# Graph network with four normalised layers, last pass: order of the two products on TensorE, four buffers of residual sums, the small operations of a pair of steps moved into its odd step, the exponential issued behind the rows

## Chip, cores, metric

The kernel runs on one core of a Trainium2 chip. The metric is the device time of one execution in microseconds (us); lower is better.

## The reference, cut to what matters

Four graph layers follow each other on 50,000 nodes of 256 numbers with 25,000 edges; each adds its result to x and normalises the row. The change lies in the second half of the last layer, a graph attention with 4 heads:

```python
h = (x @ W.T).reshape(N, H, C)                  # made by an earlier pass, kept in memory
e = leaky_relu(a_s[src] + a_d[dst])             # edges, and one loop per node
p = exp(e - m[dst])                             # m: largest e of the node
denom = segment_sum(p, dst)
alpha = p / (denom[dst] + 1e-16)
out = segment_sum(alpha[:, :, None] * h[src], dst)
out = elu(out + bias) + x
x = layernorm(x + out)                          # so 2 x + elu(...)
```

An earlier pass has summed the edges of each node into a table (sum of weighted rows, sum of weights, largest e). The last pass has to bring in the loop of the node itself, divide, apply elu, add twice x, normalise and write the result.

## The kernel before, in words

The kernel is a row of phases with a barrier between them; the last is `last_pass` (line 1669). It goes over the nodes in NS = 98 steps of 512 nodes (128 partitions, J = 4 nodes each). Every engine has its own program, written out by hand with semaphores: `l_sync`, `l_scalar`, `l_gpsimd`, `l_vector`, `l_tensor`. An engine works strictly through its list; `run_beats` calls `body(k)` for each step and makes a loop of four steps in the middle. `k.plus(3)` is the step three later, `k.slot(2)` is 0 in an even and 1 in an odd step. Two neighbouring steps (an even one and the odd one after it) form a pair; the small operations on weights are done once for a pair.

What one step k is, in the order of the data:

- SyncE loads the table (`tt`, L1739), the node's own h (`ht`, L1724) and x (`xt`, L1718), four buffers each; the first two are loaded as soon as GpSimd has used the old content (semaphores `oS`, `oh`), x as soon as the sum `rr` is made (`r`).
- VectorE, once for a pair: `factors` (L1851 to L1859: logit of the loop, leaky relu, maximum, two differences `dd`); ScalarE takes their exponential `ww` (`exps`, L1772); VectorE `shares` (L1865 to L1872: product, sum, reciprocal, and the shares `cc`).
- GpSimd `shared(k)` (L1819, two large products, one after the other): `oh` = own h times its shares, then `oS` = table sum times its shares.
- TensorE adds the two by multiplying each with an identity matrix into two banks of PSUM (L1761, four matmuls, shown as eight passes).
- ScalarE `relu_exp(k)`: relu (L1778) and exponential (L1780) of that sum into `ex`; VectorE joins them to elu in PSUM (L1882), and makes `rr` = 2 x + elu (L1886).
- VectorE takes mean and variance of `rr` (L1890 statistics, L1894 aggregation into `mv`), and the negative mean `neg` (L1897).
- GpSimd `rstd(k)`: L1825 adds epsilon, L1828 takes the power -1/2, L1831 multiplies it with `neg` into `nm`.
- ScalarE `normed(k)` (L1787, four operations): the normalised rows `y`; `store` (L1792) sends them off.

What sets the order around the change: VectorE does step k (elu, `rr`, statistics, aggregation, `neg`) and then, in an even k, `factors` of the pair k+4, and in an odd k, `shares` of the pair k+3. ScalarE's body k is: in an odd k `exps` of the pair k+3, then `relu_exp(k+1)`, `store(k-2)`, `normed(k-1)`. GpSimd's body k is `rstd(k)`, then `shared(k+3)`, so that the products of a later step stand behind L1831 of this one. `rr` has two buffers, so L1886 of step k waits for `normed(k-2)`.

Of the kernel before, what the change touches and what calls it, by code (L numbers as in the profile page):

```python
# [57 lines left out]
def beat(s, period):  # L58
    return Beat(s, s % period, s // period, period)
# [21 lines left out]
def gnn_program(nc, x, src, dst, ea256, ea64,  # L81
# [8 lines left out]
    N, D = x.shape  # L90
# [49 lines left out]
    def live(k, total):  # L140
        return not (k.known() and k.s >= total)

    ctx = ExitStack()
    with ctx:
# [1528 lines left out]
        def last_pass(xin, xout, H):  # L1673
# [91 lines left out]

            def l_scalar(act):
                def exps(k):

                    p = k.turn(2)
                    act.wait_ge(r["d"], 2 * (p + 1))  # L1770
                    wait(act, r["cc"], p)
                    act.activation(ww, dd, ACT.Exp).then_inc(r["w"], 1)  # L1772

                def relu_exp(k):
                    b = k.slot(2)
                    act.wait_ge(r["o"], k.s + 1)
                    wait(act, r["elu"], k.s + 2 * Z - 1)
                    act.activation(ex[:, b, :, :], banks(k), ACT.Relu, scale=-1.0).then_inc(r["mn"], 1)  # L1778
                    act.wait_ge(r["mn"], k.s + Z + 1)
                    act.activation(ex[:, b, :, :], ex[:, b, :, :], ACT.Exp, scale=-1.0).then_inc(r["ex"], 1)  # L1780

                def normed(k):
                    b = k.slot(2)
                    act.wait_ge(r["nm"], k.s + ZP + 1)
                    act.wait_ge(n_w[k.slot(NB)], 16 * k.turn(NB) + 48 * USES[k.slot(NB)])
                    for j in range(J):
                        act.activation(y[:, k.slot(NB), j, :], rr[:, b, j, :], ACT.Identity, bias=nm[:, b, j:j + 1], scale=rsd[:, b, j:j + 1]).then_inc(r["y"], 1)  # L1787
# [51 lines left out]
                run_beats(pool, NS, body, NB)  # L1839

            def l_vector(v):
                def factors(k):

                    p = k.turn(2)
                    c0 = 6 * p
# [4 lines left out]
                    M = pair_cols(tt, k, MC)  # L1850
                    v.tensor_tensor(out=l1, in0=pair_cols(ht, k, D), in1=pair_cols(ht, k, D + H), op=ALU.add).then_inc(r["small"], 1)  # L1851
                    v.wait_ge(r["small"], c0 + 1)
                    v.scalar_tensor_tensor(out=es, in0=l1, scalar=SLOPE, in1=l1, op0=ALU.mult, op1=ALU.max).then_inc(r["small"], 1)
                    v.wait_ge(r["small"], c0 + 2)
                    v.tensor_tensor(out=top, in0=M, in1=es, op=ALU.max).then_inc(r["small"], 1)  # L1855
                    v.wait_ge(r["small"], c0 + 3)
                    wait(v, r["w"], p)
                    v.tensor_tensor(out=dd[:, 0, :, :], in0=M, in1=top, op=ALU.subtract).then_inc(r["d"], 1)
                    v.tensor_tensor(out=dd[:, 1, :, :], in0=es, in1=top, op=ALU.subtract).then_inc(r["d"], 1)  # L1859

                def shares(k):
                    p = k.turn(2)
                    c0 = 6 * p
                    v.wait_ge(r["w"], p + 1)
                    v.tensor_tensor(out=t1, in0=pair_cols(tt, k, SC), in1=ww[:, 0, :, :], op=ALU.mult).then_inc(r["small"], 1)  # L1865
                    v.wait_ge(r["small"], c0 + 4)
                    v.scalar_tensor_tensor(out=den, in0=t1, scalar=1e-16, in1=ww[:, 1, :, :], op0=ALU.add, op1=ALU.add).then_inc(r["small"], 1)
                    v.wait_ge(r["small"], c0 + 5)
                    v.reciprocal(den, den).then_inc(r["small"], 1)  # L1869
                    v.wait_ge(r["small"], c0 + 6)  # L1870
                    wait(v, r["oS"], k.s - 2)
                    v.tensor_tensor(out=cc[:, k.slot(NB) // 2, :, :, :].rearrange("p i j h -> p i (j h)"), in0=ww.rearrange("p i j h -> p i (j h)"),  # L1872
                                    in1=den.rearrange("p (a j) h -> p a (j h)", a=1).to_broadcast([P, 2, 2 * J * H]), op=ALU.mult).then_inc(r["cc"], 1)

                for s in (0, 2):
                    factors(beat(s, NB))
                    shares(beat(s, NB))

                def body(k):
                    b = k.slot(2)  # L1880
                    v.wait_ge(r["ex"], k.s + Z + 1)
                    v.scalar_tensor_tensor(out=banks(k), in0=ex[:, b, :, :], scalar=-1.0, in1=banks(k), op0=ALU.add, op1=ALU.max).then_inc(r["elu"], 1)  # L1882
                    v.wait_ge(r["elu"], k.s + 2 * Z + 1)
                    v.wait_ge(n_x[k.slot(NB)], 16 * (k.turn(NB) + 2 * USES[k.slot(NB)] + 1))
                    wait(v, r["y"], J * (k.s + Z - 1))
                    v.scalar_tensor_tensor(out=rr[:, b, :, :], in0=xt[:, k.slot(NB), :, :], scalar=2.0, in1=banks(k), op0=ALU.mult, op1=ALU.add).then_inc(r["r"], 1)  # L1886
                    v.wait_ge(r["r"], k.s + Z + 1)
                    wait(v, r["mv"], J * (k.s + Z))
                    for j in range(J):
                        v.bn_stats(st[:, j, :], rr[:, b, j, :]).then_inc(r["st"], 1)  # L1890
# [11 lines left out]
                run_beats(v, NS, body, NB)  # L1902
            return l_sync, l_scalar, l_gpsimd, l_vector, l_tensor


# [58 lines left out]
```

## Time and profile before

| what | value |
|---|---|
| median of 3 runs (5603.62 to 5611.01) | 5607.14 us |
| the profiled execution: its own time | 5607.39 us |
| its span, first to last instruction | 5605.7 us |
| busy in the span: PE, VectorE, ScalarE, GpSimd | 75%, 66%, 35%, 65% |
| mean granted TensorE clock in the span | 0.877 |

The busy shares belong to many stages with different limits; the last pass is the stretch from 4982.3 us (first product on GpSimd) to the end. In timelines each row is: start in us, duration in us, engine, line, operation, output and input, count, and in brackets the idle time before it and what ended it. PE is TensorE, DVE VectorE, ACT ScalarE, POOL GpSimd.

### The profile page before, as it was taken

To read this page: it belongs to the slowest core of one execution; us is meant where nothing else is said; L and a number is where in the kernel's file an instruction comes from. 1 tells how busy PE (TensorE), PEld (TensorE's weight loads), DVE (VectorE), ACT (ScalarE), POOL (GpSimd) and SP (SyncE) were. 2 spreads that over 40 slices of the span, in tenths; PEclk is the share of its full clock that TensorE was granted. 3 is DMA by queue.
4 is the path that set the end of the run, shared out by engine and by line. 5 is a ranking of instruction groups with operands and counts; after the bars stand their busy time and mean duration, and the time that the engine had idled before them with its cause. 6 is when DMAs were issued, how large, how long until landed. Compare 5 with 4: busy or idle time off the path is not lost. (4 is left out here: it accounts for less than half of the span.)

```text
span 5605.7 us, 69994 instructions
## 1 busy us (share of the span) xinstructions
PE 4198.1 (75%) x16758; PEld 2833.2 (51%) x16758; DVE 3703.2 (66%) x10203; ACT 1961.7 (35%) x3345; POOL 3623.0 (65%) x3319
## 2 busy tenths in 40 slices
PE   2277679999999999999999977766788500036666
PEld 1155445556666666666666667665666400012222
DVE  2155456666666666666666567777888765568887
ACT  0011135532222222222222222226777400026666
POOL 7488644443555555655555567775778777778887
PEclk6688889999999999999999988887998855569988
DMA  9988789985433333333333244438999733359997
GB/s 376 292 156 153 149 266 366 365 317 188 144 128 123 119 119 126 126 117 119 117 124 124 73 138 140 135 130 280 335 335 336 253 95 94 95 181 354 350 347 274
DMA packets 497174, 1129.62 MB, mean 202 GB/s; under 512 B 164006, under 2 KB 246906, under 8 KB 497030
## 3 DMA queue, kind: packets, MB, share of 16 engines
q1 hardware_dynamic: 331530, 866.20, 44.4%
q0 software_dynamic: 113184, 174.84, 12.9%
q10 hardware_dynamic: 52316, 87.06, 4.5%
q8 instruction: 41, 0.67, 0.1%
q14 instruction: 103, 0.84, 0.0%
HBM read 627.40 MB, written 543.83 MB: 209 GB/s over the span
## 5 line engine op out<-in xcount | busy, mean ns | idle before, releaser
L1067 PE MATMUL psum<-W2b,arena 128*128 128x256 f32 x3136 | 725.2, 379 | 0.0
L799 DVE TENSOR_SCALAR arena<-arena 128x256 f32<-128x256 f32 x784 | 462.8, 651 | 366.3 <-POOL arena L794 361.7
L1048 PE MATMUL psum<-arena,W1b 128*128 128x512 f32 x1568 | 699.1, 599 | 0.0
L1067 PEld LDWEIGHTS psum<-W2b,arena 128*128 128x128 f32 x3136 | 573.1, 190 | 66.3 <-issue 0.5
L1761 PE MATMUL psum<-arena,ident 128*128 128x512 f32 x784 | 416.8, 682 | 203.8 <-POOL arena L1819 201.4
L959 ACT ACTIVATE arena<-psum,hbias 128x512 f32<-128x512 f32 x392 | 269.4, 687 | 822.6 <-PE psum L1048 822.6
L1048 PEld LDWEIGHTS psum<-arena,W1b 128*128 128x128 f32 x1568 | 289.8, 190 | 402.8 <-issue 402.8
L1192 POOL DMA_INDIRECT tab<-arena,IDX x392 | 405.1, 1033 | 122.7 <-issue 89.5
L1610 POOL DMA_INDIRECT ad_d<-arena,FE x392 | 397.7, 1015 | 131.6 <-issue 118.6
L790 POOL TENSOR_TENSOR arena<-arena,lneps 128x4 f32<-128x4 f32 x196 | 41.6, 212 | 672.0 <-DVE arena L786 671.2
L917 POOL DMA_INDIRECT xd_d<-arena,FE x360 | 378.2, 1050 | 99.9 <-issue 97.1
L440 POOL DMA_INDIRECT tab<-arena x196 | 311.2, 1588 | 164.8 <-DMA tab<-zero 65.3
L1555 PE MATMUL psum<-Wg,arena 128*128 128x264 f32 x1568 | 405.5, 416 | 9.7 <-DVE arena L1629 9.7
L1251 PE MATMUL psum<-ident,arena 128*128 128x128 f32 x24 | 5.6, 418 | 523.1 <-DVE arena L1419 512.1
L1761 PEld LDWEIGHTS psum<-arena,ident 128*128 128x128 f32 x784 | 161.2, 216 | 458.6 <-issue 410.4
L1819 POOL TENSOR_TENSOR arena<-arena 128x1024 f32<-128x1024 f32 x196 | 368.3, 1900 | 10.9 <-DVE arena L1872 7.8
L1024 PE MATMUL psum<-W2a,arena 128*128 128x256 f32 x1568 | 357.2, 381 | 9.0 <-ACT arena L945 9.0
L1555 PEld LDWEIGHTS psum<-Wg,arena 128*128 128x128 f32 x1568 | 318.5, 209 | 71.1 <-DVE arena L1629 11.4
L752 PE MATMUL psum<-arena,W1a 128*128 128x512 f32 x784 | 354.1, 595 | 0.0
L702 POOL DMA_INDIRECT fe_d<-EID,FIRST x196 | 198.9, 1015 | 236.5 <-ACT arena L727 199.8
L1024 PEld LDWEIGHTS psum<-W2a,arena 128*128 128x128 f32 x1568 | 299.6, 191 | 92.3 <-issue 54.0
L577 PE MATMUL psum<-arena,NEG 128*128 128x324 f32 x500 | 169.3, 502 | 233.1 <-ACT arena L388 190.5
(256 smaller groups left out, 9302.7 us busy)
## 6 DMA issues: line engine op xcount, KB each, us to landing
arena<-tab SPq DMA_DIRECT2D x194, 544.0 KB
arena<-x_d SPq DMA_DIRECT2D x202, 512.0 KB, 6.5
arena<-in_x SPq DMA_DIRECT2D x194, 512.0 KB, 5.1
x_d<-arena SPq DMA_DIRECT2D x194, 512.0 KB, 2.9
tab<-zero SPq DMA_DIRECT2D x11, 5832.0 KB, 54.8
tab<-blank SPq DMA_DIRECT2D x97, 544.0 KB
h_d<-arena SPq DMA_DIRECT2D x97, 528.0 KB, 4.5
arena<-h_d SPq DMA_DIRECT2D x97, 528.0 KB, 6.4
```

The costliest lines, as they stand in the source:

```text
L440: pool.indirect_dma_start(out=tab0[:, :], out_offset=bass.IndirectOffsetOnAxis(ap=sidx[:, s, j:j + 1], axis=0), in_=comb[:, s % NC, j, :], ...
L752: last = pe.matmul(psum[:, 4 + 2 * b + g, :], W1a[:, f, g * P:(g + 1) * P], hT[:, b, f, :], start=(f == 0), stop=(f == FH - 1))
L799: v.tensor_scalar(y[:, j, :], r[:, j, :], self.mv[:, j, 0:1], self.rs[:, j:j + 1], ALU.subtract, ALU.mult).then_inc(self.s["y"], 1)
L917: pool.indirect_dma_start(out=xd_d[:, :], out_offset=bass.IndirectOffsetOnAxis(ap=FE[:, s * J + j:s * J + j + 1], axis=0), in_=x2[:, s % 2 ...
L1024: last = pe.matmul(outA(j), p3y[:, f, j * P:(j + 1) * P], W2a[:, f, :], start=(f == 0), stop=(f == FH - 1))
L1048: last = pe.matmul(psum[:, HB[c], :], W1b[:, f, c * P:(c + 1) * P], x1T[:, f, :], start=False, stop=(f == FH - 1))
L1067: last = pe.matmul(outB(j), hid[:, c, j * P:(j + 1) * P], W2b[:, c, :], start=(c == 0), stop=(c == KH - 1))
L1192: pool.indirect_dma_start(out=tab[:, :], out_offset=bass.IndirectOffsetOnAxis(ap=IDX[:, 2, c:c + 1], axis=0), in_=fin[:, s % NG, j, :], in ...
L1555: last = pe.matmul(psum[:, 2 + j, 0:HW], xT[:, k.slot(2), f, j * P:(j + 1) * P], Wg[3][:, f, :], start=(f == 0), stop=(f == FH - 1))
L1610: pool.indirect_dma_start(out=ad_d[:, :], out_offset=bass.IndirectOffsetOnAxis(ap=FE[:, c:c + 1], axis=0), in_=hs[:, k.slot(NB), j, D + H3 ...
L1761: last = pe.matmul(psum[:, b + i, :], ident[:, :], a[:, k.slot(2), 2 * i:2 * i + 2, :].rearrange("p j d -> p (j d)"), start=(n == 0), stop ...
L1819: pool.tensor_tensor(out=a[:, b, :, :].rearrange("p j (h c) -> p j h c", h=H), in0=t[:, k.slot(NB), :, 0:D].rearrange("p j (h c) -> p j h ...
```

## The change

Five edits in the last pass, nothing else:

1. TensorE: first both matmuls of `oh` (own h), as soon as `oh` is there, then both of `oS`. Before, it waited for both and went bank by bank.
2. `rr` has four buffers; L1886 (now L1903) waits for `normed(k-4)`.
3. VectorE: `neg` of step k-1 is made in step k, behind elu.
4. VectorE: `factors` and `shares` are cut in seven pieces, and all of them for pair k+3 stand in the odd step k: `heads` behind elu and `neg`, `slopes` behind `rr`, `maxima` and `below` behind the statistics (`below` where the even step has a small memset), `sums`, `totals` and `shares` behind the aggregation.
5. ScalarE: `exps` of the pair k+3 comes at the end of the odd body, behind `relu_exp(k+1)` and `normed(k-1)`.

```diff
-            rr = take([2, J, D])
+            rr = take([NB, J, D])
...
-                    pe.wait_ge(r["oS"], k.s + 1)
-                    pe.wait_ge(r["oh"], k.s + 1)
                     wait(pe, r["r"], k.s + Z - NB + 1)
-                    for i in range(2):
-                        for n, a in enumerate((oh, oS)):
+                    for n, (a, made) in enumerate(((oh, "oh"), (oS, "oS"))):
+                        pe.wait_ge(r[made], k.s + 1)
+                        for i in range(2):
...
                 def body(k):
-                    if k.slot(2) == 1 and live(k.plus(3), NS):
-                        exps(k.plus(3))
                     if live(k.plus(1), NS):
                         relu_exp(k.plus(1))
...
                         normed(k.plus(-1))
+                    if k.slot(2) == 1 and live(k.plus(3), NS):
+                        exps(k.plus(3))
...
+                def heads(k):
                     for n in (k, k.plus(1)):
                         b = n.slot(NB)
                         v.wait_ge(gd[b], 16 * (n.turn(NB) + GD[b] + 1))
...
+                    v.tensor_tensor(out=l1, in0=pair_cols(ht, k, D), in1=pair_cols(ht, k, D + H), op=ALU.add).then_inc(r["small"], 1)
+
+                def slopes(k):
+                    v.wait_ge(r["small"], 6 * k.turn(2) + 1)
...
+                def maxima(k):
+                    for n in (k, k.plus(1)):
+                        b = n.slot(NB)
                         v.wait_ge(n_t[b], 16 * (n.turn(NB) + 2 * USES[b] + 1))
...
+                def sums(k):
+                    v.wait_ge(r["w"], k.turn(2) + 1)
+                    v.tensor_tensor(out=t1, in0=pair_cols(tt, k, SC), in1=ww[:, 0, :, :], op=ALU.mult).then_inc(r["small"], 1)
...
+                def negated(k):
+                    b = k.slot(2)
+                    v.wait_ge(r["mv"], J * (k.s + Z + 1))
+                    wait(v, r["nm"], k.s + ZP - 1)
+                    v.tensor_scalar(neg[:, b, :], mv[:, b, :, 0], -1.0, None, ALU.mult).then_inc(r["neg"], 1)
...
                 def body(k):
-                    b = k.slot(2)
+                    b, b4 = k.slot(2), k.slot(NB)
+                    odd = b == 1 and live(k.plus(3), NS)
                     v.wait_ge(r["ex"], k.s + Z + 1)
                     v.scalar_tensor_tensor(out=banks(k), in0=ex[:, b, :, :], scalar=-1.0, in1=banks(k), op0=ALU.add, op1=ALU.max).then_inc(r["elu"], 1)
+                    if not (k.known() and k.s == 0):
+                        negated(k.plus(-1))
+                    if odd:
+                        heads(k.plus(3))
...
-                    wait(v, r["y"], J * (k.s + Z - 1))
-                    v.scalar_tensor_tensor(out=rr[:, b, :, :], in0=xt[:, k.slot(NB), :, :], scalar=2.0, in1=banks(k), op0=ALU.mult, op1=ALU.add).then_inc(r["r"], 1)
+                    wait(v, r["y"], J * (k.s + Z - NB + 1))
+                    v.scalar_tensor_tensor(out=rr[:, b4, :, :], in0=xt[:, b4, :, :], scalar=2.0, in1=banks(k), op0=ALU.mult, op1=ALU.add).then_inc(r["r"], 1)
+                    if odd:
+                        slopes(k.plus(3))
...
+                    if odd:
+                        maxima(k.plus(3))
+                    v.wait_ge(r["ve"], k.s + ZP - 1)
                     v.wait_ge(r["st"], J * (k.s + Z + 1))
-                    v.memset(gap, 0.0)
+                    if odd:
+                        below(k.plus(3))
+                    else:
+                        v.memset(gap, 0.0)
...
-                    v.wait_ge(r["mv"], J * (k.s + Z + 1))
-                    wait(v, r["nm"], k.s + ZP - 1)
-                    v.tensor_scalar(neg[:, b, :], mv[:, b, :, 0], -1.0, None, ALU.mult).then_inc(r["neg"], 1)
-                    if b == 0 and live(k.plus(4), NS):
-                        factors(k.plus(4))
-                    elif b == 1 and live(k.plus(3), NS):
-                        shares(k.plus(3))
+                    if odd:
+                        for part in (sums, totals, shares):
+                            part(k.plus(3))
```

The two places where the order counts, first on VectorE in an odd step of the last pass. Before (in the brackets are the semaphores that a row waits for: `n_ex` is `ex` from ScalarE, `n3_w` the exponential `ww`, `n_y` the rows of `normed`, `rows_in`, `table_in` and `g_d` the loads, `n3_oS` GpSimd's product; the rest is VectorE's own, and `n_nm` and `n_ve` come from GpSimd's `rstd`):

```order
L1882 SCALAR_TENSOR_TENSOR psum<-arena,psum 128x1024 [waits n_ex]
L1886 SCALAR_TENSOR_TENSOR arena<-arena,psum 128x1024 [waits n_y,rows_in1,n_elu]
L1890 BN_STATS arena<-arena 128x6 [waits n_mv,n_r]
L1890 BN_STATS arena<-arena 128x6 x3
L1892 MEMSET arena 128x2 [waits n_st]
L1894 BN_AGGR arena<-arena 128x2 x4
L1897 TENSOR_SCALAR arena<-arena 128x4 [waits n_nm,n_mv]
L1865 TENSOR_TENSOR arena<-arena 128x32 [waits n3_w]
L1867 SCALAR_TENSOR_TENSOR arena<-arena 128x32 [waits n3_small]
L1869 RECIPROCAL arena<-arena 128x32 [waits n3_small]
L1872 TENSOR_TENSOR arena<-arena 128x64 [waits n3_oS,n3_small]
L1882 SCALAR_TENSOR_TENSOR psum<-arena,psum 128x1024 [waits n_ex]
```

The same odd step now, up to the wait for the exponential:

```order
L1895 SCALAR_TENSOR_TENSOR psum<-arena,psum 128x1024 [waits n_ex]
L1885 TENSOR_SCALAR arena<-arena 128x4 [waits n_nm,n_mv]
L1845 TENSOR_TENSOR arena<-arena 128x32 [waits g_d1,g_d0]
L1903 SCALAR_TENSOR_TENSOR arena<-arena,psum 128x1024 [waits n_y,rows_in1,n_elu]
L1849 SCALAR_TENSOR_TENSOR arena<-arena 128x32 [waits n3_small]
L1909 BN_STATS arena<-arena 128x6 [waits n_mv,n_r]
L1909 BN_STATS arena<-arena 128x6 x3
L1856 TENSOR_TENSOR arena<-arena 128x32 [waits n3_small,table_in1,table_in0]
L1862 TENSOR_TENSOR arena<-arena 128x32 [waits n3_small,n3_w,n_st,n_ve]
L1863 TENSOR_TENSOR arena<-arena 128x32
L1919 BN_AGGR arena<-arena 128x2 x4
L1867 TENSOR_TENSOR arena<-arena 128x32 [waits n3_w]
```

What moved: `neg` (L1897) stood behind its own step's aggregation and is now L1885 behind the next step's elu; the five operations of `factors`, which stood at the end of the even step, are now L1845, L1849, L1856, L1862 and L1863 between the large operations of the odd step; L1867, `sums`, waits in the same step for the exponential of what L1863 has just made.

Then ScalarE in an odd step. Before (`n3_d` are VectorE's differences, `n3_o` TensorE's sum, `n_nm` GpSimd's L1831):

```order
L1772 ACTIVATE arena<-arena 128x64 [waits n3_cc,n3_d]
L1778 ACTIVATE arena<-psum 128x1024 [waits n_elu,n3_o]
L1780 ACTIVATE arena<-arena 128x1024 [waits n_mn]
L1792 DMA out_x<-arena 128x1024 [waits n_y]
L1787 ACTIVATE arena<-arena 128x256 [waits rows_out2,n_nm]
L1787 ACTIVATE arena<-arena 128x256 x3
```

And now:

```order
L1777 ACTIVATE arena<-psum 128x1024 [waits n_elu,n3_o]
L1779 ACTIVATE arena<-arena 128x1024 [waits n_mn]
L1791 DMA out_x<-arena 128x1024 [waits n_y]
L1786 ACTIVATE arena<-arena 128x256 [waits rows_out2,n_nm]
L1786 ACTIVATE arena<-arena 128x256 x3
L1771 ACTIVATE arena<-arena 128x64 [waits n3_cc,n3_d]
```

What moved: the pair's exponential (L1772, now L1771) stood first and stands last, behind relu, exponential and rows.

## Rows read from the trace of the kernel before

**Rows 1.** Busy time of each engine in one stretch of 100 us, columns as named:

```profile
core 0: us, PE busy (x) PEld busy (x) DVE busy (x) ACT busy (x) POOL busy (x), PEclk, DMA share, GB/s
5100.00:5200.00 100.00, 63.85 (x132) 24.89 (x132) 87.41 (x278) 70.53 (x113) 86.05 (x84) 0.97 0.99 359
```

**Rows 2.** Line L1882 (elu): duration ns min/median/max, first and last start:

```profile
L1882 DVE SCALAR_TENSOR_TENSOR psum<-arena,psum x98: 1215/1224/1230, 4995.0 to 5590.8; 128x1024 f32<-128x1024 f32 x98
```

**Rows 3.** The chain of work that ended last, 5203 to 5235 us:

```profile
5204.36 1.03 ACT arena L1778
...
5223.55 5.41 PE psum L1761 x8
...
5229.06 1.03 ACT arena L1778
```

**Rows 4.** Who waited for whom in the last pass: total us, times, longest:

```profile
DVE arena L1886 <- ACT arena L1787: 16.8, 24, 0.8
```

**Rows 5.** Timeline of VectorE, 5211 to 5226 us:

```profile
5211.37 0.28 DVE L1894 BATCH_NORM_AGGREGATE arena<-arena 128x2 f32<-128x6 f32 x3
5211.78 0.17 DVE L1897 TENSOR_SCALAR arena<-arena 128x4 f32<-128x4 f32 x1
...
5213.33 1.23 DVE L1882 SCALAR_TENSOR_TENSOR psum<-arena,psum 128x1024 f32<-128x1024 f32 x1 [0.27 <-issue]
5214.78 1.22 DVE L1886 SCALAR_TENSOR_TENSOR arena<-arena,psum 128x1024 f32<-128x1024 f32 x1 [0.23 <-DVE psum L1882]
...
5217.68 0.28 DVE L1894 BATCH_NORM_AGGREGATE arena<-arena 128x2 f32<-128x6 f32 x3
...
5223.94 0.19 DVE L1865 TENSOR_TENSOR arena<-arena 128x32 f32<-128x32 f32 x1
...
5225.01 1.22 DVE L1882 SCALAR_TENSOR_TENSOR psum<-arena,psum 128x1024 f32<-128x1024 f32 x1
```

**Rows 6.** Timeline of GpSimd, 5211 to 5217 us:

```profile
5211.73 0.20 POOL L1825 TENSOR_TENSOR arena<-arena,lneps 128x4 f32<-128x4 f32 x1 [1.57 <-DVE arena L1894]
...
5213.09 0.20 POOL L1831 TENSOR_TENSOR arena<-arena 128x4 f32<-128x4 f32 x1
5213.25 3.76 POOL L1819 TENSOR_TENSOR arena<-arena 128x1024 f32<-128x1024 f32 x2
```

**Rows 7.** Timeline of TensorE: a quick batch, and batches after long idle times:

```profile
5004.81 9.20 PE L1761 MATMUL psum<-arena,ident 128*128 128x512 f32 x16 [4.38 <-POOL arena L1819]
...
5023.08 5.22 PE L1761 MATMUL psum<-arena,ident 128*128 128x512 f32 x8 [3.63 <-POOL arena L1819]
...
5217.14 3.69 PE L1761 MATMUL psum<-arena,ident 128*128 128x512 f32 x8 [1.46 <-POOL arena L1819]
...
5241.84 10.20 PE L1761 MATMUL psum<-arena,ident 128*128 128x512 f32 x16 [3.15 <-POOL arena L1819]
```

**Rows 8.** Timeline of TensorE's weight loads, one before each pass:

```profile
5219.39 0.19 PEld L1761 LDWEIGHTS psum<-arena,ident 128*128 128x128 f32 x1 [0.24 <-issue]
5219.82 0.19 PEld L1761 LDWEIGHTS psum<-arena,ident 128*128 128x128 f32 x1 [0.24 <-issue]
```

**Rows 9.** Timeline of ScalarE, 5217 to 5225 us:

```profile
5217.81 2.06 ACT L1787 ACTIVATE arena<-arena 128x256 f32<-128x256 f32 x4
5219.78 0.24 ACT L1772 ACTIVATE arena<-arena 128x64 f32<-128x64 f32 x1
5220.95 1.02 ACT L1778 ACTIVATE arena<-psum 128x1024 f32<-128x1024 f32 x1 [0.93 <-PE psum L1761]
...
5222.97 2.06 ACT L1787 ACTIVATE arena<-arena 128x256 f32<-128x256 f32 x4
```

**Rows 10.** Timeline of all engines, 4989 to 4991 us, VectorE waiting for the exponential:

```profile
4989.99 0.26 ACT L1772 ACTIVATE arena<-arena 128x64 f32<-128x64 f32 x1 [8.90 <-DVE arena L1859]
4990.28 0.19 DVE L1865 TENSOR_TENSOR arena<-arena 128x32 f32<-128x32 f32 x1 [0.32 <-ACT arena L1772]
```

**Rows 11.** Timelines of GpSimd and VectorE, 5453 to 5458 us:

```profile
5453.52 3.77 POOL L1819 TENSOR_TENSOR arena<-arena 128x1024 f32<-128x1024 f32 x2
...
5453.71 1.77 DVE L1853 SCALAR_TENSOR_TENSOR arena<-arena 128x32 f32<-128x32 f32 x1
```

More of the change, by code:

```diff
@@ L1786, in normed @@
                     for j in range(J):
-                        act.activation(y[:, k.slot(NB), j, :], rr[:, b, j, :], ACT.Identity, bias=nm[:, b, j:j + 1], scale=rsd[:, b, j:j + 1]).then_inc(r["y"], 1)
+                        act.activation(y[:, k.slot(NB), j, :], rr[:, k.slot(NB), j, :], ACT.Identity, bias=nm[:, b, j:j + 1], scale=rsd[:, b, j:j + 1]).then_inc(r["y"], 1)
                 def store(k):
@@ L1841, in l_vector @@
             def l_vector(v):
-                def factors(k):
-                    p = k.turn(2)
-                    c0 = 6 * p
+                def heads(k):
                     for n in (k, k.plus(1)):
@@ L1848, in factors @@
                         v.wait_ge(gd[b], 16 * (n.turn(NB) + GD[b] + 1))
-                        v.wait_ge(n_t[b], 16 * (n.turn(NB) + 2 * USES[b] + 1))
[L1850 to L1853, printed above, removed]
@@ L1854, in factors @@
-                    v.wait_ge(r["small"], c0 + 2)
-                    v.tensor_tensor(out=top, in0=M, in1=es, op=ALU.max).then_inc(r["small"], 1)
-                    v.wait_ge(r["small"], c0 + 3)
+                    v.tensor_tensor(out=l1, in0=pair_cols(ht, k, D), in1=pair_cols(ht, k, D + H), op=ALU.add).then_inc(r["small"], 1)
+                def slopes(k):
+                    v.wait_ge(r["small"], 6 * k.turn(2) + 1)
+                    v.scalar_tensor_tensor(out=es, in0=l1, scalar=SLOPE, in1=l1, op0=ALU.mult, op1=ALU.max).then_inc(r["small"], 1)
@@ L1857, in factors, with below @@
+                def maxima(k):
+                    for n in (k, k.plus(1)):
+                        b = n.slot(NB)
+                        v.wait_ge(n_t[b], 16 * (n.turn(NB) + 2 * USES[b] + 1))
+                    v.wait_ge(r["small"], 6 * k.turn(2) + 2)
+                    v.tensor_tensor(out=top, in0=pair_cols(tt, k, MC), in1=es, op=ALU.max).then_inc(r["small"], 1)
+                def below(k):
+                    p = k.turn(2)
+                    v.wait_ge(r["small"], 6 * p + 3)
                     wait(v, r["w"], p)
-                    v.tensor_tensor(out=dd[:, 0, :, :], in0=M, in1=top, op=ALU.subtract).then_inc(r["d"], 1)
+                    v.tensor_tensor(out=dd[:, 0, :, :], in0=pair_cols(tt, k, MC), in1=top, op=ALU.subtract).then_inc(r["d"], 1)
@@ L1859, in factors @@
                     v.tensor_tensor(out=dd[:, 1, :, :], in0=es, in1=top, op=ALU.subtract).then_inc(r["d"], 1)
-                def shares(k):
[L1862 to L1868, printed above, removed]
+                def sums(k):
+                    v.wait_ge(r["w"], k.turn(2) + 1)
+                    v.tensor_tensor(out=t1, in0=pair_cols(tt, k, SC), in1=ww[:, 0, :, :], op=ALU.mult).then_inc(r["small"], 1)
@@ L1869, in shares, with totals @@
+                def totals(k):
+                    v.wait_ge(r["small"], 6 * k.turn(2) + 4)
+                    v.scalar_tensor_tensor(out=den, in0=t1, scalar=1e-16, in1=ww[:, 1, :, :], op0=ALU.add, op1=ALU.add).then_inc(r["small"], 1)
+                def shares(k):
+                    v.wait_ge(r["small"], 6 * k.turn(2) + 5)
                     v.reciprocal(den, den).then_inc(r["small"], 1)
-                    v.wait_ge(r["small"], c0 + 6)
+                    v.wait_ge(r["small"], 6 * k.turn(2) + 6)
@@ L1873, in shares @@
                                     in1=den.rearrange("p (a j) h -> p a (j h)", a=1).to_broadcast([P, 2, 2 * J * H]), op=ALU.mult).then_inc(r["cc"], 1)
+                def negated(k):
[3 more added lines that the diff above has]
+                    v.tensor_scalar(neg[:, b, :], mv[:, b, :, 0], -1.0, None, ALU.mult).then_inc(r["neg"], 1)
                 for s in (0, 2):
-                    factors(beat(s, NB))
-                    shares(beat(s, NB))
+                    for part in (heads, slopes, maxima, below, sums, totals, shares):
+                        part(beat(s, NB))
                 def body(k):
-                    b = k.slot(2)
+                    b, b4 = k.slot(2), k.slot(NB)
+                    odd = b == 1 and live(k.plus(3), NS)
                     v.wait_ge(r["ex"], k.s + Z + 1)
                     v.scalar_tensor_tensor(out=banks(k), in0=ex[:, b, :, :], scalar=-1.0, in1=banks(k), op0=ALU.add, op1=ALU.max).then_inc(r["elu"], 1)
+                    if not (k.known() and k.s == 0):
+                        negated(k.plus(-1))
+                    if odd:
+                        heads(k.plus(3))
                     v.wait_ge(r["elu"], k.s + 2 * Z + 1)
-                    v.wait_ge(n_x[k.slot(NB)], 16 * (k.turn(NB) + 2 * USES[k.slot(NB)] + 1))
-                    wait(v, r["y"], J * (k.s + Z - 1))
-                    v.scalar_tensor_tensor(out=rr[:, b, :, :], in0=xt[:, k.slot(NB), :, :], scalar=2.0, in1=banks(k), op0=ALU.mult, op1=ALU.add).then_inc(r["r"], 1)
+                    v.wait_ge(n_x[b4], 16 * (k.turn(NB) + 2 * USES[b4] + 1))
+                    wait(v, r["y"], J * (k.s + Z - NB + 1))
+                    v.scalar_tensor_tensor(out=rr[:, b4, :, :], in0=xt[:, b4, :, :], scalar=2.0, in1=banks(k), op0=ALU.mult, op1=ALU.add).then_inc(r["r"], 1)
+                    if odd:
+                        slopes(k.plus(3))
                     v.wait_ge(r["r"], k.s + Z + 1)
@@ L1889, in body @@
                     for j in range(J):
-                        v.bn_stats(st[:, j, :], rr[:, b, j, :]).then_inc(r["st"], 1)
+                        v.bn_stats(st[:, j, :], rr[:, b4, j, :]).then_inc(r["st"], 1)
+                    if odd:
+                        maxima(k.plus(3))
+                    v.wait_ge(r["ve"], k.s + ZP - 1)
                     v.wait_ge(r["st"], J * (k.s + Z + 1))
-                    v.memset(gap, 0.0)
+                    if odd:
+                        below(k.plus(3))
+                    else:
+                        v.memset(gap, 0.0)
                     for j in range(J):
                         v.bn_aggr(mv[:, b, j, :], st[:, j, :]).then_inc(r["mv"], 1)
-                    v.wait_ge(r["mv"], J * (k.s + Z + 1))
-                    wait(v, r["nm"], k.s + ZP - 1)
-                    v.tensor_scalar(neg[:, b, :], mv[:, b, :, 0], -1.0, None, ALU.mult).then_inc(r["neg"], 1)
-                    if b == 0 and live(k.plus(4), NS):
-                        factors(k.plus(4))
-                    elif b == 1 and live(k.plus(3), NS):
-                        shares(k.plus(3))
+                    if odd:
+                        for part in (sums, totals, shares):
+                            part(k.plus(3))
                 run_beats(v, NS, body, NB)
+                negated(beat(NS - 1, NB))
             return l_sync, l_scalar, l_gpsimd, l_vector, l_tensor
```

## The prediction

> **What bounds the last pass now.** First the stretch itself. Between the first and the last elu lie 97 steps in 595.8 us [rows 2], 6.14 us a step, 12.28 a pair. Then the busy times of a calm stretch [rows 1]: 132 matmul passes, eight a step, are 16.5 steps in 100 us, and the DMA engines are busy 0.99 of it at 359 GB/s. So the transfers alone need 99/16.5 = 6.0 us a step, and no reordering can gain much more than 0.14 us a step. GpSimd at 86 and VectorE at 87 of 100 us are close behind. Then the chain [rows 3]: from relu (L1778) at 5204.36 to relu at 5229.06 are four steps, 24.70 us, and the chain goes round through ScalarE, VectorE, GpSimd's products, a TensorE batch of 5.41 us and back. This is a ring of three steps (products of step k+3 follow the mean and variance of step k), and the change is aimed at it. What to see: transfers, two engines and the ring all lie within some 13% of one another, so a gain is capped, while a new wait costs its full length.
>
> **Part by part.** *Heads' product first.* A quick batch takes 3.69 us [rows 7] with 0.43 from pass to pass [rows 8]; with the first four passes done while GpSimd makes the second product, 3.69 - 4 x 0.43 = 1.97 us stay behind that product: 1.72 less in the ring. *Four buffers.* L1886 waited 16.8 us in all for the rows of L1787 [rows 4]; this wait goes. By themselves these two would bring the pair to the transfers' 12.0 us, not lower.
>
> *Negative mean behind the next elu.* GpSimd's L1831 waits for it, and queued behind L1831 are both products of a step three later, and behind those TensorE and ScalarE. Before, L1897 ran while GpSimd was still at its power (L1825 at 5211.73, L1831 at 5213.09 [rows 6]; L1897 done at 5211.95 [rows 5]), so it cost nothing. Now GpSimd, once early, stands until VectorE has got through a whole elu of the next step.
>
> *Small operations in the odd step, exponential behind rows.* `sums` in odd step k waits for an exponential that ScalarE takes up only after relu and exponential of step k+1 and the rows of step k-1. Relu of k+1 waits for TensorE, that for GpSimd's products of k+1, these for L1831 of step k-2, and that for the negative mean made behind the elu of step k-1. And elu of step k+1 stands behind `sums` and `shares`. So from the elu of one even step to that of the next there is a closed ring, once round per pair. Counted from the end of elu in even step k-1:
>
> - negative mean 0.17 [rows 5]; to GpSimd 0.08 (aggregation ends 5211.65, L1825 starts 5211.73 [rows 5, 6]); L1831 to product 0.16, two products 3.76 [rows 6]: 4.17
> - to TensorE 0.13, four passes behind the second product 1.97, to relu 0.12 [rows 6 to 9]: 6.39
> - relu start to rows start 2.02, rows to exponential 1.97 [rows 9], exponential to `sums` 0.29 [rows 10]: 10.67
> - `sums` to next elu 1.07 (5223.94 to 5225.01), half of the 0.27 that the loop's jump costs in every second odd step 0.14, elu 1.22 [rows 5]: 13.10
>
> So even with TensorE at its upper clock a pair takes 13.10 us instead of 12.28.
>
> *The clock in this ring.* TensorE ends the odd step's batch at about 11.6 on this count and takes up the next even one at 13.10 + 2.4 = 15.5: 3.9 us idle, in front of the very batch that is in the ring. In the timeline of the pass before, the nine batches with the longest idle ahead of them (3.09 us and more) were all slow: 5.22 us or more for eight passes against 3.69, and 9.20 to 10.20 for sixteen (the first and the longest of the nine [rows 7]), which at the upper level would be 16 x 0.43 + 0.26 = 7.14. Of the others 19 of 67 were slow. The granted clock, 0.97 in the calm stretch [rows 1], is then at its lower level, half, for part of the batch. The extra is 1.53 (5.22) to 3.06 us (10.20); 0.16 of it is hidden, as four quick passes (1.72) take less than one product (1.88). I take 1.8, near the lower end, because the usual slow batch is 5.41 [rows 3], 1.72 more than a quick one. A pair then takes 13.10 + 1.8 = 14.9.
>
> *VectorE's own way round* is shorter but not by much. Even step, elu end to next elu end: 5217.96 - 5214.56 = 3.40, plus 1.22: 4.62 [rows 5]. GpSimd, after its products (4.17), needs 0.07 + 1.36 + 0.16 to its next ones [rows 6], which run from 5.76 to 7.64 and 9.52. `slopes` comes up at 4.62 + 0.23 + 1.22 = 6.07, in the first product, and `maxima` at about 9.1 (7.64 and some 1.5 for the statistics), in the second. At 5453.71 such an operation took 1.77 us instead of 0.19, with a product of GpSimd starting at 5453.52 [rows 11]: it sat until that product, the first of two in 3.77 us, had ended. So `slopes` waits 1.57 and `maxima` 0.4. The differences are then done at about 10.0, the exponential could start at 10.1, and the pair would close at 12.8. The ring through ScalarE (exponential at 10.38, or 12.2 at the lower clock) is later. That stall is therefore hidden in the forecast; if the ring were not there, it would be the price. The Trainium skill (SBUF — State Buffer, "Who interferes with whom") has this as a rule: a VectorE instruction with two SBUF inputs and a GpSimd instruction that reads SBUF exclude each other for a whole instruction, and whichever comes first goes first. The rule speaks against spreading such small operations among GpSimd's products; the trace agrees on the side shown, 1.77 us against 0.19. By the rule VectorE's way round is the 12.8 above, without it some 2 us less.
>
> *Loads and stores* keep their order on SyncE and ScalarE. They follow GpSimd's products and the sums of VectorE, so they are issued later with the rest; at 14.9 a pair the engines would be busy 12.0/14.9 = 0.8, and nothing waits for them. A pair's tables are needed later than before.
>
> **Sum.** The first pair has its products made ahead, and the last three steps have no small operations: five steps as before, 5 x 6.14 = 30.7 us. The 46 pairs between: 46 x 14.9 = 685.4. Together 716.1 against 595.8: 120.3 us more. The profiled execution took 5607.4 us, 0.3 from the median of the runs: 5607.4 + 120.3 = 5728 us. What a measurement of this kernel can tell from no change is about 0.2%, 11 us.
>
> **Rivals.**
> - *TensorE stays at the upper clock.* Then the ring is 13.10: 46 x 13.10 + 30.7 = 633.3, 37.5 more, 5645 us. For it: with the heads' product first TensorE starts sooner. Against: nine of nine slow after such idle. It decides if the even batches run like the quick one in [rows 7]. Chance 0.15.
> - *The clock costs all of the largest extra in every pair:* 13.10 + 3.06 - 0.16 = 16.0, 46 x 16.0 + 30.7 = 766.7, 170.9 more, 5778 us. It is the upper end of the forecast's own case; beyond it 0.05.
> - *Faster: the old ring shortened, no new one.* If ScalarE reached the pair's exponential before `sums` asks for it (that is, if relu of k+1 came some 3 us earlier than I count), the pair would fall to what the transfers take, 12.0: 97 x (6.14 - 6.0) = 14 us less, 5593 us. For it: old ring and chain [rows 3] do lose 1.72 us and a wait. Against: every link above is the order of an engine's own list or a semaphore, and VectorE's stalls alone would hold the pair at 12.8, which is 46 x 12.8 + 30.7 = 619.5, 24 us more. Chance 0.05.
> - *No change:* VectorE's way round without its stalls is some 2 us shorter than 12.8, and with a ring near 12.3 gains and losses would cancel. Chance 0.03.
>
> The forecast's own case has 0.72. The range reaches from the upper clock, less 7 us because the 13.10 may be off by 0.15 (a dozen links read to 0.01), to the largest extra: 5638 to 5778 us. It leaves out 0.13. Slower has 0.92, no change 0.03, faster 0.05.
>
> **What would show it.** Elu of VectorE in pairs of a short (about 4.6 us) and a long step (about 10); `sums` (L1867) waiting for ScalarE's L1771, 1.5 us or more a pair, where it waited for nothing; GpSimd's L1830 waiting for L1885; TensorE's granted clock under 0.9 in the pass and slow batches in the even steps; L1849 and L1856 with means far above 0.19 us; transfers at 0.8 of the time. It would be wrong if `sums` found its exponential ready, or if the steps stayed even at 6 us.

## The result and the profile after

The changed kernel takes 5738.6 us (median of 8 runs, 5735.3 to 5742.1) against 5602.9 us before (8 runs, 5595.4 to 5611.0): ratio 1.0244, 95% interval 1.0233 to 1.0255, so 136 us slower. The profiled execution took 5738.63 us, its span is 5736.9 us.

The line of elu in the last pass (before: [rows 2]), with its first and last start:

```profile
L1895 DVE SCALAR_TENSOR_TENSOR psum<-arena,psum x98: 1204/1215/1230, 4990.9 to 5721.9; 128x1024 f32<-128x1024 f32 x98
```

731.0 us for 97 steps instead of 595.8: all of the loss, 135.2 us, lies here. A hundred us of the pass, by engines (before: [rows 1]):

```profile
core 0: us, PE busy (x) PEld busy (x) DVE busy (x) ACT busy (x) POOL busy (x), PEclk, DMA share, GB/s
5200.00:5300.00 100.00, 62.77 (x102) 25.30 (x103) 78.55 (x214) 51.45 (x82) 68.80 (x67) 0.77 0.82 278
```

No engine is near its limit any more, the transfers run at 0.82 and TensorE's granted clock is 0.77. So what is left is waiting. The waits of the pass (waiting line, whom for, us in total, times, longest):

```profile
POOL arena L1830 <- DVE arena L1885: 195.3, 48, 4.5
DVE arena L1867 <- ACT arena L1771: 133.5, 48, 3.5
ACT arena L1786 <- POOL arena L1830: 47.7, 47, 2.1
```

Three waits, 47 or 48 times each: once a pair. Before, GpSimd never waited for the negative mean, VectorE waited for the exponential twice in the pass (0.7 us) and ScalarE's rows for L1831 twice (3.4 us). Now GpSimd waits for the negative mean (L1885) and VectorE's `sums` (L1867) for the exponential (L1771); the third, ScalarE's rows (L1786) for L1830, is that of the even step's rows, which hang on the first wait. One turn of the circle in the timeline (all engines):

```profile
5301.62 1.02 ACT L1777 ACTIVATE arena<-psum 128x1024 f32<-128x1024 f32 x1 [6.50 <-PE psum L1760]
...
5303.64 2.06 ACT L1786 ACTIVATE arena<-arena 128x256 f32<-128x256 f32 x4
5305.60 0.24 ACT L1771 ACTIVATE arena<-arena 128x64 f32<-128x64 f32 x1
...
5305.87 0.19 DVE L1867 TENSOR_TENSOR arena<-arena 128x32 f32<-128x32 f32 x1 [3.38 <-ACT arena L1771]
...
5306.95 1.22 DVE L1895 SCALAR_TENSOR_TENSOR psum<-arena,psum 128x1024 f32<-128x1024 f32 x1
...
5308.08 0.16 DVE L1885 TENSOR_SCALAR arena<-arena 128x4 f32<-128x4 f32 x1
5308.38 0.20 POOL L1830 TENSOR_TENSOR arena<-arena 128x4 f32<-128x4 f32 x1 [4.53 <-DVE arena L1885]
...
5308.58 3.76 POOL L1818 TENSOR_TENSOR arena<-arena 128x1024 f32<-128x1024 f32 x2
...
5310.53 5.64 PE L1760 MATMUL psum<-arena,ident 128*128 128x512 f32 x8 [5.60 <-POOL arena L1818]
```

Read downwards from the first relu: relu, rows, exponential, `sums`, elu, negative mean, L1830, products, a TensorE batch whose first eight passes take 5.64 us after 5.60 us of idle, and behind them the next relu at 5316.30. From the end of elu (5308.17) the product starts 0.41 later, as counted; relu to rows to exponential are 2.02 and 1.96, exponential to `sums` 0.27. The product of the turn before and the relu of the next one stand in the same timeline, outside these rows:

```profile
5292.89 3.76 POOL L1818 TENSOR_TENSOR arena<-arena 128x1024 f32<-128x1024 f32 x2
...
5316.30 1.02 ACT L1777 ACTIVATE arena<-psum 128x1024 f32<-128x1024 f32 x1 [5.61 <-PE psum L1760]
```

So from product to relu the two turns take 8.73 us (5292.89 to 5301.62) and 7.72 us (5308.58 to 5316.30). The TensorE batches that begin such a turn, every one after more than 5.5 us of idle:

```profile
5202.69 10.09 PE L1760 MATMUL psum<-arena,ident 128*128 128x512 f32 x16 [5.91 <-POOL arena L1818]
5218.37 9.12 PE L1760 MATMUL psum<-arena,ident 128*128 128x512 f32 x16 [5.59 <-POOL arena L1818]
5233.40 10.09 PE L1760 MATMUL psum<-arena,ident 128*128 128x512 f32 x16 [5.91 <-POOL arena L1818]
```

Two pairs are 5233.40 - 5202.69 = 30.71 us, one is 15.36. An even batch and the odd one behind it follow each other without a gap here, sixteen passes in all, and take 9.12 and 10.09 in turn where the prediction counted 7.14 for quick ones. From 5034 us on every batch of the pass is like this.

VectorE's small operations, next to GpSimd's products:

```profile
5298.29 3.76 POOL L1818 TENSOR_TENSOR arena<-arena 128x1024 f32<-128x1024 f32 x2
...
5299.63 0.60 DVE L1856 TENSOR_TENSOR arena<-arena 128x32 f32<-128x32 f32 x1
5300.27 1.83 DVE L1862 TENSOR_TENSOR arena<-arena 128x32 f32<-128x32 f32 x1
...
5302.12 0.37 DVE L1919 BATCH_NORM_AGGREGATE arena<-arena 128x2 f32<-128x6 f32 x4
...
5313.80 0.19 DVE L1849 SCALAR_TENSOR_TENSOR arena<-arena 128x32 f32<-128x32 f32 x1
5313.85 3.76 POOL L1818 TENSOR_TENSOR arena<-arena 128x1024 f32<-128x1024 f32 x2
```

L1856 (`maxima`) and L1862 (the first of `below`) sit until the first and the second product end; `slopes` (L1849) starts 0.05 us ahead of the product.

### The profile page after: what moved, and what is told of

The parts are those of the page before. It is cut to its first block and busy times, and to the rows that moved or that the text cites. A ratio compares the mean times of both kernels' runs of the same rounds, so it can differ in the third digit from the quotient of the medians.

```text
span 5736.9 us, 70022 instructions
## 1 busy us (share of the span) xinstructions
PE 4239.7 (74%) x16758; PEld 2853.5 (50%) x16758; DVE 3759.4 (66%) x10156; ACT 1961.0 (34%) x3345; POOL 3623.1 (63%) x3319
## 5 line engine op out<-in xcount | busy, mean ns | idle before, releaser
L1760 PE MATMUL psum<-arena,ident 128*128 128x512 f32 x784 | 466.7, 761 | 286.6 <-POOL arena L1818 286.6
L1760 PEld LDWEIGHTS psum<-arena,ident 128*128 128x128 f32 x784 | 186.7, 248 | 565.8 <-POOL arena L1818 312.2
```

## Experiments

The theory at this point: a ring, closed once per pair, made by two edits together (late negative mean, late exponential), and made longer by TensorE's clock. Its rivals: the late negative mean alone; VectorE's held-up operations; lost clock by the split batch. All ratios are to the kernel before, timed beside each on the same chip. Its medians there lay between 5602.8 and 5607.8 us, so a difference in us between two runs is good to some 5 us. Where times of a pair are given, they come from the first and last start of elu or from batches on TensorE.

### One edit of the changed kernel undone or moved

**own_neg**: the negative mean behind its own aggregation.

```diff
-                    if not (k.known() and k.s == 0):
-                        negated(k.plus(-1))
...
                         v.bn_aggr(mv[:, b, j, :], st[:, j, :]).then_inc(r["mv"], 1)
+                    negated(k)
...
-                negated(beat(NS - 1, NB))
```

> The changed kernel with the negative mean put back behind its own step's aggregation (the other four edits stay). Ring theory: the pair is closed by the ring product, TensorE, relu, rows, exponential, sums, next elu. With the negative mean back, GpSimd's next products wait only for the shares (ready at 5307.03 in the changed kernel's profile) and not for the elu and negative mean behind them (product at 5308.58): 1.5 us less per pair of 15.36, 46 x 1.47 = 68 us less than the changed kernel, about 5670 us, still 1.2% above before. Rival 1, the late negative mean alone is the cause: back to about 5600. Rival 2, the cause is VectorE's small operations held up by GpSimd's products: no change, about 5738.

Measured 5613.0 us, ratio 1.0022 (1.0011 to 1.0032). That is 126 us less than the changed kernel, not 68, and at the number of the first rival. In the pass (the profiled execution was the quickest of the nine, 5592.4 us):

```profile
5100.00:5200.00 100.00, 69.00 (x132) 24.95 (x132) 91.44 (x261) 67.58 (x107) 83.99 (x81) 0.93 0.95 345
```

The clock is at 0.93 instead of 0.77. My expectation kept the slow batches; with 1.5 us less in the ring the idle time ahead of the batches fell too (mostly to 2.4 us and less), most batches became quick (29 of the 38 between 5100 and 5330 us), and the ring went under the rest of the work: `sums` waits for the exponential 9 times in the pass instead of 48, 8.2 us in all. So either the negative mean alone is the cause, or the clock falls out together with it. This run does not tell; b_neg and warm do.

**exps_mid**: the exponential between `relu_exp(k+1)` and the rows.

```diff
                         relu_exp(k.plus(1))
+                    if k.slot(2) == 1 and live(k.plus(3), NS):
+                        exps(k.plus(3))
...
                         normed(k.plus(-1))
-                    if k.slot(2) == 1 and live(k.plus(3), NS):
-                        exps(k.plus(3))
```

> The changed kernel with the pair's exponential between relu_exp(k+1) and the rows of step k-1. Ring theory: the 1.97 us from rows to exponential leave the ring, 46 x 1.97 = 90 us less than the changed kernel, about 5648 us; sums waits for ScalarE 1.3 us a pair instead of 2.7. Rival, the late negative mean is what counts and the exponential only fills idle time: 5738. Rival, the held-up small operations of VectorE: 5738.

Measured 5662.8 us, ratio 1.0113 (1.0096 to 1.0130): 76 of the 90 us. `sums` waits less:

```profile
DVE arena L1867 <- ACT arena L1771: 56.7, 47, 1.5
```

1.2 us a pair instead of 2.8. The negative mean is as late as before, yet 76 us went: the exponential is in the ring. Where the other 14 us stayed was not followed.

**exps_first**: the exponential back at the head of ScalarE's odd body (edit 5 undone).

```diff
+                    if k.slot(2) == 1 and live(k.plus(3), NS):
+                        exps(k.plus(3))
                     if live(k.plus(1), NS):
                         relu_exp(k.plus(1))
...
-                    if k.slot(2) == 1 and live(k.plus(3), NS):
-                        exps(k.plus(3))
```

> The changed kernel with the exponential back at the start of ScalarE's odd body. Ring theory: ScalarE now stands at the differences (ready 9.4 us after the even elu, late because of VectorE's hold-ups), and relu, exponential and elu of step k+1 follow: 9.4 + 0.1 + 0.16 + 2.1 + 0.06 + 1.22 + 0.14 = 13.2 us a pair; TensorE's clock is out of the ring. 46 x (15.36 - 13.2) = 99 us less, about 5640 us. Rival, the order of ScalarE does not matter: 5738; rival, with the exponential in time everything falls to what the transfers take: about 5590.

Measured 5642.0 us, ratio 1.0079 (1.0062 to 1.0096), as the ring theory gave. Now ScalarE stands at the exponential until the differences come:

```profile
ACT arena L1771 <- DVE arena L1863: 255.6, 49, 10.5
```

It stands there because edit 4 makes the differences late; even so the exponential behind the rows costs 97 us more than in front.

**early_small**: `heads`, `slopes`, `maxima` and `below` all directly behind elu of the odd step.

```diff
                     if odd:
-                        heads(k.plus(3))
+                        for part in (heads, slopes, maxima, below):
+                            part(k.plus(3))
...
-                    if odd:
-                        slopes(k.plus(3))
...
-                    if odd:
-                        maxima(k.plus(3))
...
-                    if odd:
-                        below(k.plus(3))
-                    else:
-                        v.memset(gap, 0.0)
+                    v.memset(gap, 0.0)
```

> The changed kernel with heads, slopes, maxima and below all between elu and the sum of the odd step, before GpSimd's products begin; nothing else. The hold-up of L1862 (1.83 us) and L1856 (0.6 us) should go, and the differences be ready some 4 us earlier. Ring theory: ScalarE comes to the exponential no sooner, so the time stays at 5738 within 10 us. Rival, the hold-up on VectorE is the price: 2 us a pair less, about 5650 us.

Measured 5739.5 us, ratio 1.0254 (1.0237 to 1.0271): nothing changed, although the hold-ups are gone (L1856 and L1862 both have a median of 193 ns, where the changed kernel has 603 and 1827) and `sums` is ready earlier and waits longer:

```profile
DVE arena L1867 <- ACT arena L1771: 203.2, 48, 5.0
```

133.5 us had become 203.2: what the small operations saved was added to the wait. The hold-ups lay beside the ring.

### The clock, and the late negative mean alone

**warm**: TensorE multiplies zeros ahead of the even batches, into a bank that the heads' product starts anew; nothing else of the computation changes.

```diff
                     wait(pe, r["r"], k.s + Z - NB + 1)
+                    if k.slot(2) == 0 and not (k.known() and k.s < 4):
+                        pe.wait_ge(r["w"], k.turn(2) + 1)
+                        for n in range(3):
+                            pe.matmul(psum[:, b, :], ident[:, :], zero[:, 0:512], start=True, stop=True)
```

> The changed kernel, and TensorE does three additional matmuls (identity times zeros, into a bank that the heads' product then starts anew) ahead of every even step from step 4 on, once the exponential of that step's pair is there, so that it is not idle before the batch that lies in the ring. Clock theory: the even batches run at the upper level, the ring closes at 13.1 to 13.3 instead of 15.36 us, 46 x 2.1 = 97 us less than the changed kernel, about 5640 us. Rival, the slow batches are not what closes the ring: 5738 or more, as there is only added work.

Measured 5634.3 us, ratio 1.0050 (1.0034 to 1.0065): added work took away 104 us. The batches (L1764 the real ones, L1760 the zeros):

```profile
5200.95 2.74 PE L1760 MATMUL psum<-zero,ident 128*128 128x512 f32 x6
...
5203.27 3.76 POOL L1822 TENSOR_TENSOR arena<-arena 128x1024 f32<-128x1024 f32 x2
...
5205.23 3.85 PE L1764 MATMUL psum<-arena,ident 128*128 128x512 f32 x8 [1.54 <-POOL arena L1822]
...
5209.19 1.02 ACT L1781 ACTIVATE arena<-psum 128x1024 f32<-128x1024 f32 x1 [3.69 <-PE psum L1764]
...
5231.34 3.85 PE L1764 MATMUL psum<-arena,ident 128*128 128x512 f32 x8 [1.54 <-POOL arena L1822]
```

Two pairs in 26.11 us, 13.06 a pair, where the count with a quick batch was 13.10; the granted clock from 5200 to 5300 us is 1.00. From the first product to relu it is 5.92 us (5203.27 to 5209.19) where the changed kernel has 7.72 and 8.73. The ring without its clock part is thereby measured.

**b_neg**: the kernel before with the late negative mean alone.

```diff
                     v.scalar_tensor_tensor(out=banks(k), in0=ex[:, b, :, :], scalar=-1.0, in1=banks(k), op0=ALU.add, op1=ALU.max).then_inc(r["elu"], 1)
+                    if not (k.known() and k.s == 0):
+                        negated(k.plus(-1))
...
-                    v.tensor_scalar(neg[:, b, :], mv[:, b, :, 0], -1.0, None, ALU.mult).then_inc(r["neg"], 1)
```

> The kernel before with one edit alone: the negative mean of step k-1 behind the elu of step k. Ring theory: without the late exponential the only new ring is elu, negative mean, products, TensorE, relu, exponential, elu two steps later, 11.5 us a pair with a quick batch and 13.2 with a slow one; half of the batches slow gives about 12.4: 5600 to 5650 us. Rival, the late negative mean alone makes the 136 us: about 5735.

Measured 5650.6 us, ratio 1.0080 (1.0064 to 1.0095): the upper end of the expectation, some 45 us and not 136. Elu runs from 4995.7 to 5633.3, 13.15 us a pair. That this is the 13.2 of the two-step ring with a slow batch is not shown, and the trace speaks against it: more than half of the batches were quick, and where two quick ones follow each other (5164.83 and 5171.15) the pairs from them still take 12.93 and 13.28. VectorE waits there for the load of the table, 37 times from 4990 us on, where in the kernel before it did so 10 times (4.4 us in all):

```profile
DVE arena L1851 <- DMA arena<-tab: 34.8, 37, 2.7
```

A table is loaded when GpSimd's product has used the old one, and that product is late with the negative mean; how much of the 45 us goes this way was not tried. So alone, without the other edits, the late negative mean costs about a third of the loss; the 136 us take the late exponential as well.

### Single edits on the kernel before, and two mends

**b_heads**: edit 1 alone. **b_four**: edit 2 alone. **b_heads_four**: both. The edits are those of the change; with four buffers the wait for `ve` comes along, since the reuse of `mv` was covered by the two buffers.

```diff
+                    v.wait_ge(r["ve"], k.s + ZP - 1)
                     v.wait_ge(r["st"], J * (k.s + Z + 1))
```

> The kernel before with edit 1 alone, the heads' product first. Theory: 1.72 us (1.97 after the second product instead of 3.69) leave the old ring of three steps, 0.57 us a step, more than the transfers and VectorE leave room for, so it makes most of the 33 us that edits 1 and 2 made together: 5575 to 5590 us. Rival, the four buffers made it: no change.

> The kernel before with edit 2 alone, four buffers of the sums. Theory: the wait for the rows was 16.8 us in all, a part of it in the chain: 5590 to 5605 us. Rival, the four buffers made the 33 us: 5575.

> The kernel before with the heads' product first and four buffers of the sums (with the wait for ve that these need) alone. Theory: 1.72 us and the wait for the rows leave the old ring of three steps, and the transfers' 6.0 us a step are the end of it: 5590 to 5600 us. Rival, splitting TensorE's batch costs it the clock: slower than before.

Measured: b_heads 5577.0 us, ratio 0.9955 (0.9941 to 0.9968); b_four 5605.1 us, 1.0002 (0.9992 to 1.0012), no change; both 5574.5 us, 0.9945 (0.9931 to 0.9958). Both together lie below the 5590 that I expected as the least. Of the three edits tried alone (1, 2 and 3) the heads' product first is the one that pays, 28 us; edits 4 and 5 were not tried alone on the kernel before. With both, in the pass:

```profile
5100.00:5200.00 100.00, 72.47 (x139) 26.22 (x140) 89.92 (x282) 71.48 (x113) 88.90 (x87) 0.93 0.99 371
```

139 passes are 17.4 steps in 100 us, against 16.5 [rows 1] with the same share of 0.99 of the DMA engines; 371 GB/s against 359. The granted clock is 0.93 there and the kernel is faster than before, so the split batch is not what costs the changed kernel its clock.

**early_first**: early_small and exps_first together; the negative mean stays late.

> The changed kernel with heads, slopes, maxima and below between elu and the sum of the odd step, and the exponential back at the start of ScalarE's odd body. Theory: the differences are ready some 5.5 us after the even elu, before relu of step k+1 can start, so ScalarE does not stand and the ring through the rows is gone; VectorE's way round is about 11.3 us and the transfers' 12.0 the end of it: 5590 to 5605 us although the negative mean is still late. Rival, the late negative mean alone is the cause: it stays above 5700.

Measured 5586.1 us, ratio 0.9967 (0.9955 to 0.9978), a little under the expectation. With the differences ready early and the exponential ahead of relu the ring is gone, and the kernel is faster than before, with the negative mean still behind the next elu. It stays 12 us above edits 1 and 2 alone.

**own_early_first**: early_first with the negative mean behind its own aggregation (the diff of own_neg).

> The changed kernel with the negative mean behind its own aggregation, heads, slopes, maxima and below between elu and the sum of the odd step, and the exponential first: edits 1 and 2 kept, edit 4 in a form in which neither ring nor hold-up is left. If the small operations in the odd step are worth anything by themselves, it lies below the kernel before with edits 1 and 2 alone (0.9945 of before): 5560 to 5575 us. Rival: transfers are the end for both, the same within 0.2%.

Measured 5704.7 us, ratio 1.0179 (1.0165 to 1.0193): against both readings. One edit that had taken 126 us off the changed kernel adds 119 here. The timelines of GpSimd and VectorE tell why:

```profile
5303.27 3.76 POOL L1818 TENSOR_TENSOR arena<-arena 128x1024 f32<-128x1024 f32 x2
```

```profile
5303.43 1.78 DVE L1856 TENSOR_TENSOR arena<-arena 128x32 f32<-128x32 f32 x1
5305.25 1.83 DVE L1862 TENSOR_TENSOR arena<-arena 128x32 f32<-128x32 f32 x1
```

GpSimd, no longer waiting for the late negative mean, starts its products in the middle of the small operations. Two of them are held up, 1.78 and 1.83 us instead of 0.19 (medians over the run 1.83 and 1.83), ahead of the sum, the statistics and the exponential, that is on the path. In early_first the same two operations, both with a median of 193 ns, were through before the product began:

```profile
5308.57 0.19 DVE L1856 TENSOR_TENSOR arena<-arena 128x32 f32<-128x32 f32 x1
5308.80 0.19 DVE L1862 TENSOR_TENSOR arena<-arena 128x32 f32<-128x32 f32 x1
...
5309.49 3.76 POOL L1818 TENSOR_TENSOR arena<-arena 128x1024 f32<-128x1024 f32 x2
```

So the late negative mean kept GpSimd away for just long enough. The size fits: two hold-ups are 3.3 us a pair, `sums` is held up 1.0 us in early_first (mean 1143 ns) and not here, which leaves 2.3; elu to elu a pair takes 14.38 us here and 11.89 in early_first. TensorE's clock, 0.82 in the stretch from 5300 to 5400 us, is not the cause: relu waits for TensorE three times in the whole pass.

## Why the prediction was right, and which of its steps missed

The circle and the way it closes came as forecast, and the 136 us lie near the 120 of the sum. Three steps missed: the size of the clock term, which of VectorE's operations are held up and at what price, and the 12.0 us of the transfers.

- *The ring.* The links stand in the timeline as counted (elu to product 0.41, relu to rows 2.02, rows to exponential 1.96, exponential to `sums` 0.27), and the ring with a quick batch, counted 13.10, measured 13.06 (warm). That it takes both edits was argued from the order of the lists; own_neg (126 us less), exps_mid (76 us less), exps_first (97 us less) and b_neg (45 us alone) show it.
- *The clock term was mis-sized.* Counted 1.8 us a pair, measured 15.36 - 13.10 = 2.26: 46 x 0.46 = 21 us more. The bounds, 1.37 and 2.90, held. The 1.8 was right for every second pair: from the product to relu the turns take 7.72 and 8.73 us against 5.92 in warm, 1.8 and 2.8 more. The prediction put the usual slow batch into all of them. The idle ahead of the batch was 5.6 to 5.9 us, more than the 3.9 counted for the quick ring, as slow batches lengthen the pair and with it the idle (in warm, where they are quick, the real batches lie 3.6 and 4.1 us apart, as counted); I had worked out the idle once and not gone round again. That the longer idle makes the dearer batch is not shown: the dearer ones came after 5.91 us and the others after 5.60, but in b_neg three batches were quick after 3.12 to 3.15 us of idle, where nine of nine were slow in the pass before. Of the other batches of that pass 19 were slow, as the prediction says, but out of 80 and not of 67.
- *Luck in the total.* The five steps outside the 46 pairs took 731.0 - 46 x 15.36 = 24.4 instead of 30.7, 6 us less, which took back a part of the 21. Together 15 us over the forecast's 120.
- *VectorE's way round.* The total of the hold-ups was right and the operations wrong: `slopes` was to wait 1.57 and `maxima` 0.4; measured, `slopes` has a median of 186 ns, `maxima` of 603, and the first of `below` of 1827. The sum of the odd step follows elu 0.07 to 0.13 us later and not 0.23, as the small operations stand in between, and `slopes` came ahead of the product. That the hold-ups were hidden was right (early_small).
- *The transfers' 12.0 as the least that a pair can take* was wrong. Edits 1 and 2 alone reach 565.0/97 x 2 = 11.65 (elu from 4988.8 to 5553.8), and b_heads, with 28 us, is past the 14 us that I held possible. The step that failed was to divide by the busy share of the DMA engines as if it were a limit. It had no part in the forecast's sum.
- *The price of VectorE's hold-up if the ring were not there* was named, and there is one, but its size of 12.8 a pair stands in no run: exps_first, with the hold-ups in the way of the exponential, has 13.12, and own_early_first, with two full ones ahead of the sum, 14.38. The Trainium skill (SBUF — State Buffer, "Who interferes with whom") has as a rule that a VectorE instruction with two SBUF inputs and a GpSimd instruction that reads SBUF exclude each other for a whole instruction. The traces agree for VectorE as the one that waits, with 1.78 and 1.83 against 0.19 us.
- *The rivals.* TensorE at the upper clock did not come about, and where it was forced (warm) gave 5634 us, near the 5645 worked out for it. The faster one did not come about for the change as it stands; early_first shows that it is there to be had as soon as the differences are early and the exponential is in front.

What stays open: how far own_neg's 126 us part into the ring's own 1.5 us and the clock that came back with it was not separated, nor how much of b_neg's 45 us is the wait for the tables. Edits 4 and 5 were not tried alone.

## What to carry to other kernels

Before moving a small operation behind the next large one, follow who waits for it through all the engines, and see whether the way leads back to the same engine: a circle that closes once per pair costs its full length, however idle the engines are, and a clock that falls in the idle time makes it longer still. Cover for latency on one engine can be latency on another; and when two engines hold each other up, a wait that looks like a loss may be what keeps them apart, so edits have to be tried together and singly. Here one of the three edits tried alone was the gain (heads' product first, with the buffers 0.9945 of before).

## What the runs showed of the hardware

- A busy share of 0.99 of the DMA engines did not mean that no more could be moved: at that share they moved 359 GB/s [rows 1] and, in b_heads_four, 371 GB/s.
- GpSimd's two products follow each other at once, and in own_early_first one held-up VectorE operation got through at the end of each: 1.78 then 1.83 us. The products took 3.76 us there, as in the kernel before [rows 6].
- Six passes of zeros per pair (warm) brought the granted clock in the stretch from 5200 to 5300 us from 0.77 to 1.00 and the pair from 15.36 to 13.06 us.
